# Expert layer: the gate product in two column halves and moved ahead of the second products, the bias product in two row halves into two banks

## What was changed

The gate product of each 128 tokens is issued as two products whose weights are 64 tokens each, into the two partition halves of the bank, and stands now after the second group of first products, directly ahead of the first group of second products. The combine transpose is made twice, into partitions 0 to 63 and 64 to 127, so that the bias product can be split: output columns 0 to 255 use row half 0, columns 256 to 511 row half 1. The weights b2 are laid out for this. The bias result lies in the last half of bank T(0,0) and the first half of T(0,1), and the expert outputs that were in T(0,1) move to T(1,3), where the bias result was. TensorE gets waits for the shared banks: on the bias add before the rows' transpose, and on the top-two step before the bias product. VectorE adds the last expert of the job before ahead of the first top-two step and no more behind it.

```diff
@@ -1742,7 +1742,7 @@
     m_ye = [big2[:, 512 * k:512 * (k + 1)] for k in range(4)]
     m_acc = [big2[:, 2048 + 512 * k:2048 + 512 * (k + 1)] for k in range(2)]
     m_hid = big2[:, 4096:8192]
-    m_cT = [squares[k][0:64, 512:640] for k in range(2)]
+    m_cT = [squares[k][:, 512:640] for k in range(2)]
 
     def small(at, cols):
         return [fB[:, 512 * k + at:512 * k + at + cols] for k in range(2)]
@@ -1793,7 +1793,9 @@
         return m_hid[:, 512 * (2 * (e % 4) + s):512 * (2 * (e % 4) + s) + 512]
 
     def out_bank(e):
-        return T(1, 2) if e % 2 else T(0, 1)
+        return T(1, 2) if e % 2 else T(1, 3)
+
+    m_bias_ps = pt[0][:, 256:768]
 
     def jobs7(engine, job):
 
@@ -1848,12 +1850,16 @@
     def gate7_pe(pe, J, l, bank):
         pe.wait_ge(m_xT_r, J + 1)
         for p in range(4):
-            m = nc.tensor.matmul(bank[:, 16 * p:16 * p + 16], m_xT[l][:, 128 * p:128 * p + 128], c("m_g"), start=True, stop=True)
+            for half in (0, 64):
+                m = nc.tensor.matmul(bank[half:half + 64, 16 * p:16 * p + 16], m_xT[l][:, 128 * p + half:128 * p + half + 64], c("m_g"),
+                                     start=True, stop=True)
         m.then_inc(m_lg_r, 1)
 
     def combineT7_pe(pe, J, l, bank):
         pe.wait_ge(m_cw_r, J + 1)
-        nc.tensor.matmul(bank[0:64, 128:256], m_cw[l], eye, start=True, stop=True).then_inc(m_ct_r, 1)
+        for half in (0, 64):
+            m = nc.tensor.matmul(bank[half:half + 64, 128:256], m_cw[l], eye, start=True, stop=True)
+        m.then_inc(m_ct_r, 1)
 
     def rowsT7_act(act, J, l, bank):
         act.wait_ge(m_t_r, J + 1)
@@ -1871,7 +1877,7 @@
         act.wait_ge(m_ct_r, J + 1)
         if not isinstance(J, int) or J >= 2:
             act.wait_ge(m_b2_r, J - 1)
-        nc.scalar.copy(m_cT[l], bank[0:64, 128:256]).then_inc(m_cT_r, 1)
+        nc.scalar.copy(m_cT[l], bank[:, 128:256]).then_inc(m_cT_r, 1)
 
     def first7_pe(k):
         pe = nc.tensor
@@ -1896,7 +1902,10 @@
             pe.wait_ge(m_cT_r, J + 1)
             if not isinstance(J, int) or J:
                 pe.wait_ge(m_hb_r, J)
-            nc.tensor.matmul(T(1, 3), m_cT[l], c("m_b2")[0:64], start=True, stop=True).then_inc(m_b2_r, 1)
+            for k in range(2):
+                r, n = slice(64 * k, 64 * k + 64), slice(256 * k, 256 * k + 256)
+                m = nc.tensor.matmul(m_bias_ps[:, n], m_cT[l][r, :], c("m_b2")[r, n], start=True, stop=True)
+            m.then_inc(m_b2_r, 1)
 
         def second(J, l, g):
             for e in (2 * g, 2 * g + 1):
@@ -1918,20 +1927,24 @@
             if more:
                 if not start:
                     pe.wait_ge(m_cT_r, J + 1)
+                    pe.wait_ge(m_hb_r, J)
                 rowsT7_pe(pe, J + 1, 1 - l, T(0, 0))
             if start:
 
                 pe.wait_ge(o_h, NJ4 + 1)
             first(J, l, 0)
-            if more:
-                gate7_pe(pe, J + 1, 1 - l, T(0, 0))
             first(J, l, 1)
             if start:
                 pe.wait_ge(o_h, NJ4 + 2)
+                pe.wait_ge(m_d_r, 1)
+            if more:
+                gate7_pe(pe, J + 1, 1 - l, T(0, 0))
             second(J, l, 0)
             first(J, l, 2)
+            if more:
+                pe.wait_ge(m_d_r, J + 2)
             if start:
-                combineT7_pe(pe, J, l, T(1, 3))
+                combineT7_pe(pe, J, l, T(0, 0))
             bias2(J, l)
             second(J, l, 1)
             first(J, l, 3)
@@ -1963,7 +1976,7 @@
                 weights7_act(act, J, l)
             relu(J, l, 1)
             if start:
-                combineT7_act(act, J, l, T(1, 3))
+                combineT7_act(act, J, l, T(0, 0))
             if more:
                 weights7_act(act, J + 1, 1 - l)
             relu(J, l, 2)
@@ -2032,7 +2045,7 @@
         def bias(J):
             v.wait_ge(m_b2_r, J + 1)
             hp = h[:, bass.ds(J * 8, 8), :]
-            nc.vector.tensor_tensor(hp, hp, T(1, 3).rearrange("p (b c) -> p b c", c=C), ALU.add).then_inc(m_hb_r, 1)
+            nc.vector.tensor_tensor(hp, hp, m_bias_ps.rearrange("p (b c) -> p b c", c=C), ALU.add).then_inc(m_hb_r, 1)
 
         def last(J, l):
             v.wait_ge(m_y_r, J * 8 + 8)
@@ -2043,10 +2056,10 @@
         def job(J, l):
             more = not (isinstance(J, int) and J == NJ7 - 1)
             k = [0]
+            if not isinstance(J, int) or J:
+                last(J - 1, 1 - l)
             if more:
                 gating(v, J + 1, 1 - l, k, 0)
-            if not isinstance(J, int) or J:
-                last(J - 1, 1 - l)
             weighted(J, l, 0)
             weighted(J, l, 1)
             if more:
@@ -2082,7 +2095,7 @@
             r = slice(64 * s, 64 * s + 64)
             sp.dma_start(c("m_w1")[r], consts[r, at("m_w1", 1024 * s, 1024)]).then_inc(m_loaded, 16)
         for b in range(8):
-            sp.dma_start(c("m_b2", 64 * b, 64 * b + 64)[8 * b:8 * b + 8],
+            sp.dma_start(c("m_b2", 64 * b, 64 * b + 64)[64 * (b // 4) + 8 * b:64 * (b // 4) + 8 * b + 8],
                          consts[0:1, at("m_b2", 0, 512)].rearrange("p (e c) -> (p e) c", e=8)).then_inc(m_loaded, 16)
 
     def setup7_pool(pool):
```

## The program it belongs to

```
x_flat = layernorm(h).reshape(-1, 64)                 # 64 x 128 tokens of 64
gate_logits = x_flat @ Wg + bg + bias                 # 8 experts
topk_vals, topk_idx = top_k(gate_logits, 2)
topk_w = softmax(topk_vals)
combine = (one_hot(topk_idx, 8) * topk_w[..., None]).sum(axis=1)
h1 = relu(einsum('td,edh->teh', x_flat, W1) + b1)     # 8 experts, 64 -> 128
y = einsum('teh,ehd->ted', h1, W2) + b2               # 128 -> 64
out = h + einsum('ted,te->td', y, combine)
```

## Where the time went without the edit

| | before |
|---|---|
| median of 3 runs | 1173.85 us |
| profiled execution | 1174.21 us |
| span of its profile | 1172.4 us |
| PE busy | 1101.2 us (94%) |
| DVE busy | 866.5 us (74%) |
| ACT busy | 744.0 us (63%) |
| POOL busy | 624.6 us (53%) |
| PE share of the chain that ended last | 56% |

### Profiler output for the unedited kernel

The page is one execution under the profiler, slowest core; times in us unless marked ns, Lnnn a source line. Parts: engine busy times, 40 slices in busy tenths (PEclk is TensorE's granted clock), DMA queues, the critical chain, the costliest instruction groups (busy, mean ns, idle before and its releaser), DMA issues.

```text
span 1172.4 us, 44120 instructions
## 1 busy us (share of the span) xinstructions
PE 1101.2 (94%) x16710; PEld 753.4 (64%) x16710; DVE 866.5 (74%) x3148; ACT 744.0 (63%) x2429; POOL 624.6 (53%) x939
## 2 busy tenths in 40 slices
PE   6988979999999979999999999999999999999997
PEld 3346855555555557777777776777777764566665
DVE  5984678999999978989999975555555556766663
ACT  0126869999999945666666655555555556645453
POOL 6012458888888744666666664333333333255545
PEclk9998999999999999999999999999999999899999
DMA  7000000000000000000000000000000000000000
GB/s 248 1 1 1 2 2 2 0 0 0 0 0 0 1 2 4 1 0 0 0 0 0 0 2 2 2 2 2 3 2 2 2 2 0 1 11 20 9 18 20
DMA packets 10865, 10.67 MB, mean 9 GB/s; under 512 B 9233, under 2 KB 9873, under 8 KB 10641
## 3 DMA queue, kind: packets, MB, share of 16 engines
q1 hardware_dynamic: 10768, 9.35, 2.7%
HBM read 7.25 MB, written 2.10 MB: 8 GB/s over the span
## 4 chain that ended last, share of the span: by engine, by line
PE 56%; ACT 21%; DVE 13%; issue 7%; POOL 1%; DMA 0%; SPq 0%; ACTq 0%; DVEq 0%; POOLq 0%
ACT big L789 15%; PE bank L1535 9%; PE bank L1892 5%; PE bank L1910 5%; PE bank L1530 5%; DVE big L1351 3%; PE bank L1518 3%; PE bank L159 3%; PE bank L1199 2%; PE bank L1660 2%; PE bank L1220 2%; PE bank L1240 2%; DVE big L1387 2%; PE bank L1230 2%; PE bank L1191 2%
## 5 line engine op out<-in xcount | busy, mean ns | idle before, releaser
L789 ACT ACTIVATE big<-big 128x128 f32<-128x128 f32 x512 | 211.6, 550 | 2.6 <-DVE big L842 2.5
L789 ACT ACTIVATION_READ_ACCUMULATOR big<-big 128x1 f32 x512 | 164.8, 349 | 0.0
L620 POOL TENSOR_TENSOR big<-big 128x512 f32<-128x512 f32 x128 | 132.9, 1042 | 44.0 <-DVE big L831 42.9
L1628 POOL TENSOR_TENSOR big<-g_a,g_b 64x64 f32<-64x64 f32 x128 | 45.6, 357 | 158.7 <-DVE g_a L1618 158.7
L842 DVE CUSTOM_DVE_ANT_0 big<-bank,cst 128x128 f32<-128x128 f32 x512 | 117.9, 287 | 3.0 <-issue 2.9
L1071 POOL TENSOR_TENSOR big<-big 128x512 f32<-128x512 f32 x64 | 66.7, 1043 | 92.0 <-DVE big L1367 92.0
L1609 DVE TENSOR_TENSOR_SCAN g_t<-g_zero_r,bank 128x128 f32<-128x128 f32 x128 | 53.8, 421 | 83.1 <-ACT g_zero_r L1582 83.1
L1582 ACT ACTIVATE g_zero_r<-bank,g_bias 128x64 f32<-128x64 f32 x128 | 40.8, 319 | 88.4 <-PE bank L1535 88.4
L738 PEld LDWEIGHTS bank<-cst,big 128*128 128x128 f32 x512 | 55.8, 141 | 63.6 <-POOL big L620 24.5
L1953 ACT ACTIVATE big<-bank 128x512 f32<-128x512 f32 x128 | 66.1, 602 | 45.4 <-PE bank L1892 45.4
L1822 POOL TENSOR_TENSOR big<-big 128x512 f32<-128x512 f32 x48 | 60.9, 1269 | 63.5 <-DVE big L2029 61.0
(11 more groups left out here) (272 smaller groups left out, 3087.5 us busy)
## 6 DMA issues: line engine op xcount, KB each, us to landing
cst<-consts_dram SPq DMA_DIRECT2D x1, 3364.5 KB, 14.5
out_dram<-h SPq DMA_DIRECT2D x8, 256.0 KB, 2.6
big<-x_dram SPq DMA_DIRECT2D x3, 512.0 KB, 5.9
cst<-consts_dram SPq DMA_DIRECT2D x3, 256.0 KB
big<-x_dram SPq DMA_DIRECT2D x1, 513.0 KB, 4.1
big<-consts_dram SPq DMA_DIRECT2D x4, 96.0 KB, 2.1
cst<-consts_dram SPq DMA_DIRECT2D x4, 48.0 KB, 2.0
g_ih_exchanged<-consts_dram SPq DMA_DIRECT2D x2, 96.0 KB, 7.4
```

The source lines that it names most:

```text
L620: nc.gpsimd.tensor_tensor(P, P, a_rs[t % 4].unsqueeze(2).to_broadcast([128, 4, 128]), ALU.mult).then_inc(a_n_r, 1)
L789: m = nc.scalar.activation(P, P, ACT.Exp, bias=a_mx[tb % 4][:, k:k + 1], scale=-1.0, accum_out=a_sm[tb % 4][:, k:k + 1])
```

## Timing with the edit

New time over old: 0.9968, so close to no change.

The changed kernel takes 1169.49 us, the median of 20 runs (1167.23 to 1174.76); the kernel before took 1173.21 us in 20 runs beside them. The ratio is 0.9968 with a 95% interval of 0.9956 to 0.9979: a gain of 0.3%, clear of noise and under half a per cent.

A forecast was written before the change was run, and what follows sets the result against it. The prediction took TensorE as the bound where the change acts: 0.49 + 0.40 - 0.10 - 0.30 = 0.49 us a job, times eight about 4 us, giving 1170 us. It forecast 1169.5 us, range 1164.5 to 1174.5.

The forecast's parts named there:

- What bounds the kernel there: Expert jobs: the chain of waits holds only TensorE's products, 18.3 us a job, so savings and new waits count in full.
- The gate in column halves: Gate product: 16 instructions with 64-column weights at 0.032 us each, about 0.50 us instead of 0.99; 0.49 saved a job.
- The bias product in row halves: Bias product: two halves of 256 columns side by side take about 0.45 us instead of 0.85; 0.40 saved a job.
- The doubled combine transpose: Combine transpose made twice: its halves overlap, so 0.10 us is added to its 0.21 us.
- the second group's last product is held 0.30 us by ScalarE: First products of experts 2 and 3: starting one microsecond earlier, the last waits about 0.3 us more for an emptied bank.
- VectorE's top-two step: VectorE: starts later, but its 1.3 us or so have nearly 4 us before the bias product needs the bank.
- The 1.5 us a job: Bias product waiting for VectorE behind the last expert's add: sum becomes plus 8, 1182 us; chance of slower 0.04.
- The factor of eight: Expert layer: the 0.49 us saved per job was multiplied by eight jobs, about 4 us.

## Review

### Why the prediction was right, and which term was mis-sized

The main cause: TensorE sets the pace of the expert jobs, and the two split products take 0.84 us a job off it, of which placing the gate behind the second group of first products gives 0.39 us back, through a wait for ScalarE. With both splits and the gate left between the first and second group, a job took 17.42 us and the kernel 0.9944 of before (1166.37 us against 1174.43); as changed, a job took 17.81 us and the kernel 0.9968 of before (1169.49 us against 1173.21); a job of before took 18.26 us. 0.45 us in seven jobs and 0.41 in the last, which has no gate, are 3.6 us, and the medians differ by 3.7.

- *What bounds the kernel there: TensorE, so each saved stretch counts in full.* Right. In the middle of the expert layer the chain of waits of the changed kernel holds only TensorE's rows, as before (the 0.49 us of waiting for ScalarE are inside one of them). With the bias split alone the job fell by 0.42 us, just what the bias row fell by.
- *The gate in column halves falls from 0.99 to 0.50 us.* Nearly right: 0.57 us, plus 0.11 us less for the second products directly behind it (1.91 instead of 2.02), so 0.53 in all. The estimate of 0.032 us per instruction, read from the second products, fits the sum of both: 80 instructions in 0.57 + 1.91 = 2.48 us, 0.031 each. Kept whole in the new place, the gate took 1.00 us and the whole kernel 1173.11 us (ratio 0.9995), so the halves and not the place save the time. The second products take 1.9 us wherever a product with 64-column weights stands directly ahead of them (1.91 behind the split gate, 1.90 behind the combine transpose before), and 2.02 elsewhere, also behind the whole gate. The Trainium skill, page "TensorEngine Tiling (Array Packing)", section "Key Properties", says that a change of tiling mode drains the engine while different tiles of one mode work in parallel. The 0.11 us agree in direction; that a drain is what they are is not shown.
- *The bias product in row halves falls from 0.85 to 0.45 us.* Right: 0.43 us.
- *The doubled combine transpose costs 0.10 us more.* Too high: 0.22 us against 0.21, so 0.01. Its two column halves ran side by side.
- *Without the gate between them, the second group's last product is held 0.30 us by ScalarE.* The cause is right, and this is the mis-sized term: 0.49 us (4.33 against 3.84 for both groups). The prediction gave 0.30 without a working. In the changed kernel all four products of the group are released one by one, 0.49 us apart, by relus that pass every 0.50 us. The last one begins to load its weights at 1093.34, and the group ends 1.13 us later, at 1094.47; undisturbed it would have ended at 1090.14 + 3.84 = 1093.98. The same working on the trace of before comes near: ScalarE has emptied its fourth bank at 1096.65, 1.13 us more give 1097.78, and without the gate the undisturbed end would be 1095.40 + 1.92 = 1097.32, so an estimate of 0.46 us. With the relus of experts 0 and 1 cut to half their columns and nothing changed on TensorE, both groups took 3.79 us and the kernel 1165.30 us (0.9929 of before). The size also stood in the trace of before without any working: its last job has no gate, so its first two groups are adjacent, and they took 4.46 us in one piece, against 1.99 for a lone group:

```profile
1147.61 4.46 PE L1892 MATMUL bank<-big,cst 64*128 64x512 f32 x16
...
1154.01 1.99 PE L1892 MATMUL bank<-big,cst 64*128 64x512 f32 x8
```

- *VectorE's top-two step, later than before, has nearly 4 us of slack.* Right: 2.7 us of slack were left and no product waited for it. The 1.5 us a job that the prediction named as the way to a slower kernel did not come: VectorE's add of the last expert ended at 1094.47, before the gate logits were there at 1095.04.

The terms missed by +0.19 us (the wait), -0.09 (the transpose), -0.04 (the gate) and -0.02 (the bias product), which nearly cancel: 0.49 us a job forecast, 0.45 measured. The factor of eight was one too many for the gate and the wait, since the last job has neither change; by the prediction's own terms that is 0.09 us in all. That 1169.5 us met the measured 1169.49 us is luck: the sum gives 1169.9, the forecast went a little below it, and the 1173.85 us it started from, a median of three runs, was 0.6 us above the 1173.21 of twenty. The gain was forecast as 4.35 us and is 3.7. The gate half of the change was forecast as worth 0.19 us a job net (0.49 - 0.30) and is worth 0.03 to 0.04.

The Trainium skill, page "TensorEngine Tiling (Array Packing)", section "PSUM Bottleneck", warns that tiling makes TensorE faster and not the emptying of PSUM. This case agrees: a group of row-tiled first products fills four banks in 1.92 us, ScalarE empties them in 2.07 us, and once no other TensorE work stood between two groups, ScalarE set the pace.

### What to carry to other kernels

When TensorE is the bound, a product that uses half of the array's rows, or one that streams few columns through full weights, is a candidate for a split into halves that sit side by side: here the one fell from 0.85 to 0.43 us and the other from 0.99 to 0.57. But a short product of another kind between two groups that refill the same banks can be worth its place: it gives the emptying engine time. Here 0.57 us of gate product between the groups hid the whole 0.49 us of waiting, and the kernel with both splits and the gate unmoved (0.9944 of before) beat the one with it moved (0.9968). Before moving such a product, look for a stretch in the trace of before where it is already missing (a last iteration), and read the price there.

### What the runs showed that I had not expected

The gate's cost lay in its weights: eight instructions with 128-column weights took 0.99 us (0.12 each) and sixteen with 64-column weights 0.57 us (0.036 each), both on 16 streamed columns. Halved weights alone, one after the other, would leave it at 0.99 us. The single weight loads show what saves it: whole ones start 0.11 us apart, while of the halves two start 0.01 us apart, one for each half of the columns, and the next two 0.06 us later.

VectorE's add of the last expert, the same operation on the same shape, took 692 ns in the median before and 1399 ns after (minimum, median and maximum in the rows). Rows of the two traces by line:

```profile
L2041 DVE TENSOR_TENSOR h<-h,big x8: 683/692/693, 1042.9 to 1168.6; 128x512 f32 x6, 128x512 f32<-128x512 f32 x2
```

```profile
L2054 DVE TENSOR_TENSOR h<-h,big x8: 692/1399/1446, 1039.6 to 1163.5; 128x512 f32 x6, 128x512 f32<-128x512 f32 x2
```

Moved ahead of the top-two step, it starts as soon as GpSimd's add into h ends, and so runs beside GpSimd's next operation:

```profile
1091.64 1.27 POOL L1828 TENSOR_TENSOR h<-h,big 128x512 f32 x1 [0.19 <-POOL big L1824]
1092.87 1.05 POOL L1812 TENSOR_TENSOR big<-xc,rstd 128x512 f32 x1
```

GpSimd's row is from 1092.87 to 1093.92, VectorE's from 1093.02 to 1094.47. Before, the two did not meet (1096.21 to 1097.25 and 1097.47 to 1098.15). The changed kernel holds its own comparison: in the first five of its eight adds GpSimd's operation (L1812) starts 0.14 to 0.20 us ahead, and they took 1.40 to 1.45 us; in the last three it does not follow, and they took 0.69:

```profile
1127.22 1.27 POOL L1828 TENSOR_TENSOR h<-h,big 128x512 f32<-128x512 f32 x1
1128.59 0.69 DVE L2054 TENSOR_TENSOR h<-h,big 128x512 f32 x1 [2.60 <-POOL h L1828]
```

That the overlap is the reason is an inference from these rows, since no run changed it alone. It cost nothing here, because VectorE had slack.
